# A two-layer transformer block: layer 0's feed-forward in two parts, its index decode in four chunks of 16-bit indices

**Profile.** The page is one execution under the profiler, slowest core; times in us unless marked ns, Lnnn a source line. Parts: engine busy times, 40 slices in busy tenths (PEclk is TensorE's granted clock), DMA queues, the critical chain, the costliest instruction groups (busy, mean ns, idle before and its releaser), DMA issues.

```text
span 231.5 us, 4679 instructions; the slowest of 8 cores (224.4 to 231.5 us)
## 1 busy us (share of the span) xinstructions
PE 199.5 (86%) x1742; PEld 171.0 (74%) x1742; DVE 162.2 (70%) x325; ACT 139.9 (60%) x236; POOL 92.6 (40%) x96
## 2 busy tenths in 40 slices
...
GB/s 121 256 310 45 65 104 91 16 7 51 98 66 60 3 145 40 151 227 295 61 10 125 162 136 46 0 51 34 103 123 62 3 3 0 48 3 0 0 3 45
DMA packets 9957, 18.34 MB, mean 79 GB/s; under 512 B 2384, under 2 KB 3728, under 8 KB 9936
## 3 DMA queue, kind: packets, MB, share of 16 engines
...
## 4 chain that ended last, share of the span: by engine, by line
PE 56%; DVE 20%; SPq 7%; DMA 6%; issue 5%; ACT 4%; DVEq 0%; ACTq 0%
DVE values L822 10%; PE gu L508 7%; SPq L451 6%; PE gu L509 6%; PE gu L510 6%; PE acc L508 4%; PE acc L509 3%; PE acc L510 3%; PE pv L625 3%; DMA idx<-idx 3%; DVE mx L930 3%; DMA stk<-split 2%; PE paira L571 2%; PE pairb L571 2%; PE pairb L580 2%
## 5 line engine op out<-in xcount | busy, mean ns | idle before, releaser
L718 ACT ACTIVATE values<-bits,lut,lutd 128x1024 f32<-128x1024 uint16 (+2 forms) x40 | 42.1, 1096 | 3.8 <-DVE bits L814 3.8
L822 DVE COPY_PREDICATED values<-bits,values 128x1024 f32<-128x1024 uint16 (+2 forms) x35 | 42.1, 1203 | 0.9
L508 PE MATMUL gu<-xT,wG 128*128 128x256 f32 x112 | 33.9, 302 | 0.2 <-DVE hb L971 0.2
L509 PE MATMUL gu<-xT,wG 128*128 128x256 f32 x112 | 32.1, 286 | 0.0
L510 PE MATMUL gu<-xT,wG 128*128 128x256 f32 x112 | 32.0, 286 | 0.0
L1004 POOL TENSOR_TENSOR hs<-hb,hs 128x256 fp32r<-128x256 f32 (+1 forms) x18 | 15.4, 859 | 31.9 <-ACT hs L798 31.9
L798 ACT CAST hs<-hb 128x256 fp32r<-128x256 f32 (+1 forms) x40 | 16.1, 407 | 15.7 <-POOL hb L1032 10.5
L1032 POOL TENSOR_TENSOR hb<-hb,combB 128x256 f32<-128x256 f32 x22 | 17.0, 777 | 19.7 <-DVE hb L971 19.7
L789 ACT ACTIVATE th<-gu 128x256 f32<-128x256 f32 (+1 forms) x40 | 15.3, 382 | 15.4 <-PE gu L510 15.4
L963 DVE SCALAR_TENSOR_TENSOR th<-th,gu 128x256 f32<-128x256 f32 (+1 forms) x40 | 16.5, 413 | 10.4 <-ACT th L789 10.3
L508 PEld LDWEIGHTS gu<-xT,wG 128*128 128x128 f32 x112 | 21.6, 193 | 2.4 <-issue 0.8
...
## 6 DMA issues: line engine op xcount, KB each, us to landing
...
```

The source lines that it names most:

```text
L508: pe.matmul(out, lhs(0), rhs(0), start=start, stop=False, **more)
L509: pe.matmul(out, lhs(0), rhs(1), start=False, stop=False, **more)
L718: act.activation(value_of(r, j), bit_of(r, 0), ACT.Identity, scale=lutd[:, j:j + 1], bias=lut[:, 2 * j:2 * j + 1]).then_inc(value_done, 1)
L822: dve.copy_predicated(value_of(r, kept), bit_of(r, bit), value_of(r, other)).then_inc(select_done, 1)
```

**Timings so far.**

| | before |
|---|---|
| time, median of 3 | 231.73 us |
| the profiled execution's own time | 233.23 us |
| span of the profile, slowest core | 231.5 us |
| TensorE matmuls busy | 199.5 us (86%) |
| VectorE busy | 162.2 us (70%) |
| ScalarE busy | 139.9 us (60%) |
| GpSimd busy | 92.6 us (40%) |
| 48 to 60 us: TensorE, VectorE, ScalarE busy; granted clock | 11.80, 11.50, 11.47 us of 12; 1.00 |
| 60 to 72 us: the same | 9.17, 10.38, 7.27 us of 12; 0.74 |
| 72 to 84 us: the same | 11.39, 10.68, 9.82 us of 12; 0.97 |
| 120 to 140 us: the same | 18.23, 10.12, 9.78 us of 20; 0.83 |

**Computes.**

```python
x  = L0_attn_x                                   # (16, 256, 256) float32
xn = layernorm(x)
x  = x + attn0(xn) + ffn0(xn)                    # 16 heads of 16, causal
xn = layernorm(x)
x  = x + attn1(xn) + ffn1(xn)                    # the same with rotary embedding

# ffn0: weights are indices into a table of 16 values
w = lut[idx]                                     # gate, up: 688 x 256; down: 256 x 688; int32 indices 0..15
h = silu(xn @ gate.T) * (xn @ up.T);  y = h @ down.T

# ffn1: a shared expert of 352 hidden units, and 8 experts of 176, of which each token takes the top 2
y = sum_e comb[:, e] * (silu(xn @ w1[e].T) * (xn @ w2[e].T)) @ w3[e].T + shared(xn)
```

**Change tried.** Layer 0's tiles are worked in the order: tiles 0 to 3 of image 0, tiles 0 to 3 of image 1, tiles 4 and 5 of image 0, tiles 4 and 5 of image 1. Each part has its own sum in `acc`, added to `xt` by VectorE (YP for the first part, YF for the second). The indices are loaded as 16-bit halves, straight into the form that BIT reads, so CAST is gone. The decode has four chunks of 1024, 1024, 1024 and 704 + 512 columns instead of five of 1024, 768, 1024, 704 and 768. The 16-bit identity and masks come by DMA instead of by two VectorE copies. The owner matrix `esel` of layer 1's experts is loaded by a DMA that GpSimd issues, into the free part of layer 0's QKV weights, without a ScalarE copy. All five order lists are new.

```diff
-CHUNKS = ((0, 2 * GU_TILE), (N_GU0, N_DN0 // 2), (2 * GU_TILE, 2 * GU_TILE),
-          (4 * GU_TILE, N_GU0 - 4 * GU_TILE), (N_GU0 + N_DN0 // 2, N_DN0 // 2))
+DN_COL, GU_HALF = N_GU0, 2 * GU_TILE
+CHUNKS = ((("A", 0, GU_HALF),), (("C", 0, 4 * D),), (("A", GU_HALF, GU_HALF),),
+          (("A", 2 * GU_HALF, N_GU0 - 2 * GU_HALF), ("C", 4 * D, 2 * D)))
...
-CHUNK_OF_G, CHUNK_OF_D = (0, 0, 2, 2, 3, 3), (1, 1, 1, 4, 4, 4)
+CHUNK_OF_G, CHUNK_OF_D = (0, 0, 2, 2, 3, 3), (1, 1, 1, 1, 3, 3)
...
-SELECTS = ((0, 1, 1), (2, 3, 1), (0, 2, 2), (4, 5, 1), (6, 7, 1), (4, 6, 2), (0, 4, 3))
+SELECTS = ((0, 1, 1), (2, 3, 1), (4, 5, 1), (0, 2, 2), (6, 7, 1), (4, 6, 2), (0, 4, 3))
+SELECT_AFTER = (0, 0, 0, 2, 0, 5, 6)
...
+T0_SPLIT = 4
+FFN = [(r, j) for part in (range(0, T0_SPLIT), range(T0_SPLIT, T0)) for r in range(B) for j in part] \
+    + [(r, j) for r in range(B, R) for j in range(NF[1])]
+SUMS = ("YP:0", "YP:1", "YF:0", "YF:1", "YF:2", "YF:3")
...
     "pe": (from the maxima of image 1 on; before, then after)
-        D:0:0 STM:0:5 PV:0:1 MAX:1:0 MXM:1:0 ST:0:6 STM:0:6 MAX:1:1 MXM:1:1
-        PV:0:2 MAX:1:2 MXM:1:2 ST:0:7 STM:0:7 G:0:2 PV:0:3 MAX:1:3 MXM:1:3 V:1 MAX:1:4 MXM:1:4 MAX:1:5 MXM:1:5
-        MAX:1:6 MXM:1:6 MAX:1:7 MXM:1:7 G:0:3 NM:1 TR:0 G:0:4 D:0:1 ST:1:0 STM:1:0 ST:1:1 STM:1:1 ST:1:2 STM:1:2
-        OT:0 G:0:5 PV:1:0 ST:1:3 ST:1:4 STM:1:3 D:0:2 STM:1:4 ST:1:5 PV:1:1 STM:1:5 PROJ:0 PV:1:2 ST:1:6 ST:1:7
-        STM:1:6 D:0:3 STM:1:7 D:0:4 D:0:5 PV:1:3 TR:1 G:1:0 OT:1 X:2 G:1:1 PROJ:1 QK:2 G:1:2 G:1:3 D:1:0 VR:2 G:1:4
-        D:1:1 G:1:5 CT:2 D:1:2 G:2:0 D:1:3 D:1:4 D:1:5 G:2:1 G:2:2 MAX:2:0 MAX:2:1 MXM:2:0 G:2:3 MXM:2:1 CB0:2 G:2:4
+        STM:0:3 ST:0:4 STM:0:4 ST:0:5 PV:0:0 D:0:0 STM:0:5 PV:0:1 MAX:1:0 MXM:1:0 MAX:1:1 MXM:1:1 ST:0:6 STM:0:6
+        G:0:2 MAX:1:2 MAX:1:3 MXM:1:2 MXM:1:3 G:0:3 ST:0:7 STM:0:7 PV:0:2 MAX:1:4 MAX:1:5 MXM:1:4 MXM:1:5 G:1:0
+        G:1:1 PV:0:3 MAX:1:6 MAX:1:7 MXM:1:6 MXM:1:7 D:0:1 D:0:2 D:0:3 V:1 TR:0 NM:1 G:1:2 G:1:3 OT:0 ST:1:0 STM:1:0
+        D:1:0 D:1:1 ST:1:1 ST:1:2 STM:1:1 G:0:4 STM:1:2 PV:1:0 ST:1:3 ST:1:4 STM:1:3 G:0:5 STM:1:4 PV:1:1 ST:1:5
+        ST:1:6 STM:1:5 STM:1:6 D:1:2 D:1:3 PV:1:2 ST:1:7 STM:1:7 PROJ:0 D:0:4 D:0:5 PV:1:3 TR:1 G:1:4 OT:1 X:2 G:1:5
+        PROJ:1 QK:2 D:1:4 D:1:5 G:2:0 G:2:1 G:2:2 VR:2 G:2:3 X:3 D:2:0 G:2:4 CT:2 G:2:5 CB0:2 MAX:2:0 MXM:2:0 D:2:1
...
-                elif kind == "CAST":
-                    act.wait_ge(idx_loaded[r], 16)
-                    wait(act, bits_done, BITS * r)
-                    act.copy(idxs[:, 0:CHUNKS[r][1]], idx_of(r)).then_inc(idx_cast, 1)
...
                 elif kind == "BIT":
-                    dve.wait_ge(idx_cast, r + 1)
+                    dve.wait_ge(idx_loaded[r], 16)
...
-                elif kind == "CONST":
-                    dve.wait_ge(ident_loaded, 16)
-                    dve.tensor_copy(identb[:, :], ident[:, :]).then_inc(masks_set, 1)
-                    dve.wait_ge(mask_loaded, 16)
-                    dve.tensor_copy(flat2(maskb[:, :, :]), th[:, 0, :]).then_inc(masks_set, 1)
...
                 elif kind == "D":
-                    g = FFN_BASE[r] + j
+                    g = NTH[r, j]
                     hidden_split(pe, r, j)
-                    if j == 0:
-                        wait(pe, y_done, r)
+                    first = j == 0 or (r < B and j == T0_SPLIT)
+                    last = j == NF[r // B] - 1 or (r < B and j == T0_SPLIT - 1)
+                    if first:
+                        wait(pe, acc_read, SUM_NTH["YP" if r < B and j < T0_SPLIT else "YF", r, None])
...
-                elif kind == "YF":
-
-                    dve.wait_ge(dn_done, FFN_BASE[r + 1])
-                    if AT_DVE["YA", r, None] < AT_DVE[s]:
-                        unit_read(dve, ("PROJ", r, None))
-                    dve.tensor_tensor(xt[:, r % B, :, :], xt[:, r % B, :, :], acc[:, :, :], ALU.add).then_inc(y_done, 1)
+                elif kind in ("YP", "YF"):
+
+                    dve.wait_ge(dn_done, NTH[r, T0_SPLIT - 1 if kind == "YP" else NF[r // B] - 1] + 1)
+                    added_before(dve, s)
+                    dve.tensor_tensor(xt[:, r % B, :, :], xt[:, r % B, :, :], acc[:, :, :], ALU.add).then_inc(acc_read, 1)
...
-                elif kind == "ESEL":
-                    act.wait_ge(esel_loaded, 16)
-                    act.copy(esel, esel_raw).then_inc(esel_set, 1)
...
+                if kind == "ESEL":
+                    qkv0_read(pool)
+                    for half in range(2):
+                        at, width = half * (N_QKV - N_WO), min(N_QKV - N_WO, TE * P - half * (N_QKV - N_WO))
+                        pool.dma_start(wB[0:64, half, N_WO:N_WO + width], esel_in[:, at:at + width].bitcast(F32R))\
+                            .then_inc(esel_loaded, 16)
```

More of the change, by code:

```diff
@@ L58 @@
 T0_LAST = INTER - (T0 - 1) * P
-CHUNKS = ((0, 2 * GU_TILE), (N_GU0, N_DN0 // 2), (2 * GU_TILE, 2 * GU_TILE),
-          (4 * GU_TILE, N_GU0 - 4 * GU_TILE), (N_GU0 + N_DN0 // 2, N_DN0 // 2))
+DN_COL, GU_HALF = N_GU0, 2 * GU_TILE
+CHUNKS = ((("A", 0, GU_HALF),), (("C", 0, 4 * D),), (("A", GU_HALF, GU_HALF),),
+          (("A", 2 * GU_HALF, N_GU0 - 2 * GU_HALF), ("C", 4 * D, 2 * D)))
+WIDTH = [sum(w for _, _, w in parts) for parts in CHUNKS]
+IDX_AT = [sum(WIDTH[:c]) for c in range(len(CHUNKS))]
 N_CHUNKS = len(CHUNKS)
-CHUNK_OF_G, CHUNK_OF_D = (0, 0, 2, 2, 3, 3), (1, 1, 1, 4, 4, 4)
-CHUNK_MAX = max(w for _, w in CHUNKS)
+CHUNK_OF_G, CHUNK_OF_D = (0, 0, 2, 2, 3, 3), (1, 1, 1, 1, 3, 3)
+CHUNK_MAX = max(WIDTH)
 BITS = 4
 PAIRS = LUT // 2
-SELECTS = ((0, 1, 1), (2, 3, 1), (0, 2, 2), (4, 5, 1), (6, 7, 1), (4, 6, 2), (0, 4, 3))
+SELECTS = ((0, 1, 1), (2, 3, 1), (4, 5, 1), (0, 2, 2), (6, 7, 1), (4, 6, 2), (0, 4, 3))
+SELECT_AFTER = (0, 0, 0, 2, 0, 5, 6)
 N_GPIECE, N_DPIECE = NF[1] // 2, NF[1] // 2
@@ L77 @@
 LO_BY = {name: lo for name, _, lo in PIECES}
-FFN_BASE = [sum(NF[q // B] for q in range(r)) for r in range(R + 1)]
-CHUNK_LO_BY = ("pool", "pool", "pool", "pool", "pool")
+T0_SPLIT = 4
+FFN = [(r, j) for part in (range(0, T0_SPLIT), range(T0_SPLIT, T0)) for r in range(B) for j in part] \
+    + [(r, j) for r in range(B, R) for j in range(NF[1])]
+NTH = {tile: n for n, tile in enumerate(FFN)}
+L0_TILES = B * T0
+SUMS = ("YP:0", "YP:1", "YF:0", "YF:1", "YF:2", "YF:3")
+CHUNK_LO_BY = ("pool", "pool", "pool", "pool")
 UNIT_KINDS = ("X", "NM", "QK", "TR", "V", "VR", "OT", "CT", "CB0", "CB1", "CB2", "MAX", "ST", "PROJ")
@@ L100 @@
+        NM:1 LOAD:gu1_0 LOAD:gu1_1 LOAD:gu1_2 LOAD:gu1_3 LOAD:gu1_4 LOAD:gu1_5 LOAD:gu1_6 LOAD:dn1_0 LOAD:dn1_1
+        LOAD:dn1_2 LOAD:dn1_3 LOAD:dn1_4 LOAD:dn1_5 STK:2:0 STK:2:1 STK:2:2 STK:2:3 NM:2 LOAD:dn1_6 STK:3:0 STK:3:1
+        STK:3:2 STK:3:3 NM:3 OUT:2 OUT:3
     """,
     "pe": """
-        X:0 QK:0 V:0 X:1 MAX:0:0 MAX:0:1 WARM:11 MXM:0:0 WARM:1 MXM:0:1 WARM:3 MAX:0:2 MXM:0:2 MAX:0:3 G:0:0 MXM:0:3
-        MAX:0:4 MXM:0:4 WARM:0 WARM:9 WARM:2 MAX:0:5 WARM:8 MXM:0:5 WARM:12 MAX:0:6 MXM:0:6 WARM:6 MAX:0:7 MXM:0:7
@@ L114 @@
[L114 to L118, removed]
+        X:0 QK:0 X:1 V:0 WARM:13 WARM:8 WARM:7 MAX:0:0 WARM:0 MAX:0:1 WARM:4 MXM:0:0 WARM:10 MXM:0:1 MAX:0:2 MXM:0:2
@@ new lines @@
+        WARM:2 WARM:6 MAX:0:3 MXM:0:3 MAX:0:4 MXM:0:4 WARM:1 G:0:0 MAX:0:5 MXM:0:5 WARM:3 WARM:5 MAX:0:6 MXM:0:6
+        MAX:0:7 MXM:0:7 WARM:9 WARM:12 NM:0 QK:1 WARM:11 G:0:1 ST:0:0 STM:0:0 ST:0:1 STM:0:1 ST:0:2 STM:0:2 ST:0:3
+        STM:0:3 ST:0:4 STM:0:4 ST:0:5 PV:0:0 D:0:0 STM:0:5 PV:0:1 MAX:1:0 MXM:1:0 MAX:1:1 MXM:1:1 ST:0:6 STM:0:6
+        G:0:2 MAX:1:2 MAX:1:3 MXM:1:2 MXM:1:3 G:0:3 ST:0:7 STM:0:7 PV:0:2 MAX:1:4 MAX:1:5 MXM:1:4 MXM:1:5 G:1:0
+        G:1:1 PV:0:3 MAX:1:6 MAX:1:7 MXM:1:6 MXM:1:7 D:0:1 D:0:2 D:0:3 V:1 TR:0 NM:1 G:1:2 G:1:3 OT:0 ST:1:0 STM:1:0
@@ new lines @@
+        ST:2:2 G:2:11 ST:2:3 ST:2:4 PV:2:0 D:2:7 G:2:12 D:2:8 ST:2:5 ST:2:6 PV:2:1 G:2:13 ST:2:7 PV:2:2 MAX:3:0
+        MAX:3:1 MXM:3:0 D:2:9 G:3:0 MXM:3:1 PV:2:3 MAX:3:2 MAX:3:3 MXM:3:2 MXM:3:3 D:2:10 D:2:11 VR:3 G:3:1 MAX:3:4
+        MAX:3:5 MXM:3:4 D:2:12 G:3:2 D:2:13 MXM:3:5 CT:3 G:3:3 MAX:3:6 MAX:3:7 MXM:3:6 MXM:3:7 G:3:4 CB0:3 NM:3
+        D:3:0 G:3:5 D:3:1 CB1:3 TR:2 G:3:6 D:3:2 ST:3:0 ST:3:1 G:3:7 D:3:3 ST:3:2 ST:3:3 PV:3:0 G:3:8 ST:3:4 ST:3:5
+        PV:3:1 D:3:4 D:3:5 ST:3:6 ST:3:7 PV:3:2 G:3:9 D:3:6 PV:3:3 CB2:3 OT:2 D:3:7 G:3:10 TR:3 PROJ:2 G:3:11 G:3:12
@@ L119 @@
+        D:3:8 OT:3 G:3:13 D:3:9 PROJ:3 D:3:10 D:3:11 D:3:12 D:3:13
     """,
     "act": """
[L121 to L134, removed]
@@ L135 @@
-        ST:3:5 H:3:7 G:3:8 ST:3:6 ST:3:7 PV:3:2 H:3:8 G:3:9 G:3:10 PV:3:3 H:3:9 G:3:11 CB2:3 H:3:10 OT:3 G:3:12
-        H:3:11 G:3:13 H:3:12 H:3:13
+        VALUE:0:0 VALUE:0:1 X:0 HI:qkv0 VALUE:0:2 VALUE:0:3 VALUE:0:4 VALUE:0:5 HI:wo0 VALUE:0:6 VALUE:0:7 QK:0
+        VALUE:1:0 VALUE:1:1 X:1 VALUE:1:2 VALUE:1:3 VALUE:1:4 VALUE:1:5 VALUE:1:6 V:0 WHI:0 VALUE:1:7 VALUE:2:0
+        VALUE:2:1 VALUE:2:2 VALUE:2:3 WHI:1 G:0:0 VALUE:2:4 VALUE:2:5 VALUE:2:6 VALUE:2:7 NM:0 VALUE:3:0 QK:1 H:0:0
```

(45 more changed lines are left out.)

145 lines of the change are left out of this document (72 added, 73 removed).

**Outcome.** Change in run time: -0.55%.

| | before | after |
|---|---|---|
| time, median of 16 runs each | 232.0 us | 230.88 us |
| ratio, 95% interval | | 0.9945 (0.9919 to 0.9972) |
| the profiled execution's own time | 233.23 us | 230.85 us |
| span of the profile, slowest core | 231.5 us | 229.1 us |
| spans of all cores | 224.4 to 231.5 us | 225.0 to 229.1 us |

The kernel became 0.55% faster, clear of the noise, where 225.5 us (221.5 to 230.5), 2.7% faster, was forecast. (Executions in which one die ran at a lower clock, or that took over 1.5% more than the fastest of their kernel, are left out of each ratio but not of the medians.)

What follows compares the result with a forecast made beforehand. The prediction took the table decode as the bound until about 66 us, with TensorE nearly always busy from 72 us. Its terms summed to 231.7 − 5.6 − 1.5 + 1 = 225.6 us; it forecast 225.5 us, range 221.5 to 230.5.

Steps and rivals of the forecast that it cites:

- Five tiles' work pulled ahead: Ahead of image 1's row-maxima transport: two gate-up tiles of image 1 and three down tiles of image 0 gain 5.6 us.
- The empty products: TensorE until about 66 us: while the table decode bounds the kernel, it fills its time with products that do no work.
- Four fewer gate-up tiles as cover: At the layer boundary: four fewer gate-up tiles cover image 0's second layer norm, charged at 1 us.
- 1.5 us at the start: Kernel start: 16-bit indices drop ScalarE's 1.04 us first cast and halve the load before it, gaining 1.5 us.
- The last chunk 8 us sooner: Decode's end: the last chunk, gating layer 1's gate-up loads, comes some 8 us sooner, preventing new waits without adding gain.
- Five chunks become four: VectorE's decode: the same elements in fewer chunks save about 2 us of fixed costs, spent again on two accumulator additions.
- The slower end that I named: VectorE's selects and maxima make pulled tiles displace only empty products; accumulator readouts and thinner boundary cover add waits: about 234 us; slower 0.13.

**Why the prediction was near in its gain and wrong in its sum.**

**Main cause of the measured outcome.** The kernel became 0.55% faster (230.88 us against 232.0) where 225.5 us (221.5 to 230.5) was forecast. The change wins some 5 us up to the transport of image 1's row maxima and gives 4 of them back at the layer boundary. There GpSimd makes the low parts of layer 1's gate-up weights, 2.4 us each, at the very moment of image 0's second layer norm. One of them runs ahead of GpSimd's own step of that norm, which starts 1.2 us late; the next two hold VectorE's two normalizing instructions for 4.77 us instead of 0.74. TensorE, whose list has the normalized values' transposes next, idles 4.68 us for them, and its granted clock falls to 0.73 between 108 and 120 us, from 1.00 before the change. With GpSimd's list alone put into another order, no low part beside the normalizing instructions and two hidden-value splits ahead of the next ones, the kernel took 227.48 us and its ratio to the kernel before fell from 0.9945 to 0.9781 (0.9674 to 0.9888): an estimated 3.8 us came back, 1.2 to 6.4 by the intervals. With GpSimd's step of the norm moved ahead but the low parts right behind it, the normalizing instructions still took 4.55 us; with the low parts made to wait for them they took 0.73 us, while the weight loads still moved 268 GB/s. So it is the low parts that hold VectorE, not the DMA, and not the place of GpSimd's own step alone. The kernel with that wait took 229.88 us all the same: the low parts then delayed GpSimd's hidden-value splits, for which TensorE waited 1.53 and 2.48 us.

The Trainium skill states this as a rule ("SBUF — State Buffer", section "Who interferes with whom"): VectorE in a two-port mode, which `tensor_scalar` can enter, contends with GpSimd for one pair of ports, and so does a VectorE instruction with two SBUF inputs with a GpSimd instruction that reads SBUF; whichever starts first keeps the pair for its whole instruction, and the other blocks. The traces here agree: the normalizing instructions grew from 0.74 to 4.77 us, in step with GpSimd's two low parts, and the rotary products with two SBUF operands from 1.29 to 4.07 us. No row shows in which mode the normalizing instructions ran.

Point by point:

- *Five tiles' work pulled ahead gives 5.6 us.* Near in size: with 6.2 us more products done, the row-maxima transport of image 1 started 1.0 us later, a lead of 5.2 us. How much of it the pulling made is not shown. The empty products that TensorE was said to fill its time with until 66 us are 112 before and after, and none starts later than 55 us. What was filled is idle time and low clock: from 60 to 72 us TensorE was busy 11.22 of 12 us at granted clock 1.00, against 9.17 at 0.74. And the 1.96 us that TensorE idled there before came from the same hold as above, a predicated copy of VectorE that took 3.07 us instead of 0.96 beside a low part of GpSimd; VectorE's new list avoids it.
- *Four fewer gate-up tiles as cover of image 0's second layer norm cost 1 us.* This is the step that failed. By the start of image 0's second transposes (110.09 us, 102.17 before) the kernel had done four more gate-up tiles and four more down tiles, an estimate of 4 × 1.5 + 4 × 0.73 = 8.9 us by the pulled tiles' own durations (3.01 us for two, 2.18 for three), and was 7.9 us later: a lead of 1.0 us was left of 5.2, so the boundary cost 4.2 us, not 1. Nor was it cover: ahead of these transposes TensorE's list has one gate-up tile in both kernels, and with the same list and the low parts out of the way they started at 105.53 us with no wait. I priced the cover and did not read where GpSimd's list puts the low parts; the 3.07 us copy in the trace before was a sign of what they do.
- *1.5 us at the start.* Failed too. The first candidate values start 0.9 us sooner (8.70 against 9.63), since the table load now stands behind a wait, but image 0's stacking was issued at 23.85 us against 23.90, and its row-maxima transport started at 47.41 against 46.26, 1.15 us later. So the indices are not what starts the attention; the rows point to the QKV weights' load and split and to the 24 DMA issues of the stacking. With the table load put early the candidate values started 1.25 us sooner and the stacking 0.8, but its issues took 17.69 us instead of 16.34 and the transport came at 47.89.
- *The last chunk 8 us sooner prevents waits and adds no gain.* It came 6.7 us sooner (87.3 against 94.0). The low parts, whose loads wait for it, then came just when the layer norm needed VectorE: what was to prevent waits supplied the instructions that made one. ScalarE's new list has its share, with four of the high parts that they need ahead of these transposes, where before all stood behind; no run tells the two apart.
- *Five chunks become four, nothing net on VectorE.* Its predicated copies fell from 42.1 to 38.0 us, some 2 us of which was the held copy (3.07 us instead of 0.96), and two more additions to the sum took 0.7 us each. Its busy time still rose from 162.2 to 166.1 us, as the held instructions count as busy.
- *Not in the sum at all:* before, TensorE idled 1.77 us for the copy of the owner matrix, and ran at 0.83 of its clock from 120 to 140 us; after, this stall is gone and the clock is 1.00 there. In the kernel before, with this part of the change alone, the time was 234.65 us against 233.77: the stall was gone, but TensorE waited 1.25 us for hidden-value splits that VectorE held, since GpSimd's DMA issues had pushed them beside one of its instructions, and 2.33 us for a wait that a low part made on the other image. So this part alone gained nothing; what it gives among the others is not shown.
- *The slower end that I named*, pulled tiles that only displace empty products, and added waits at the boundary: its first half is refuted by the lead of 5.2 us, its second half happened, though not by the thin cover that it named.
